# Half-group attention steps, and expert slots that return the finished sum: one joined change to a two-layer kernel

## The chip, the cores and the metric

The kernel runs on one core of one Trainium2 chip. The metric is the device time of one execution in microseconds (us), lower is better. The clock that TensorE is granted is given as a share of 2.4 GHz; 0.50 is 1.2 GHz.

## The reference

Two layers over x of 2 x 1024 tokens of 128 numbers. What is computed, cut to what matters here:

```python
# layer 0: attention with 16 heads of 8, then top-1 experts
q = x @ Wq;  latent = (x @ Wk + x @ Wv) @ W_down_kv
k = latent @ W_up_k;  v = latent @ W_up_v
scores = clip(clip((q . k) * scale, -1e4, 1e4) * exp(-1e-4 * |i - j|), -1e4, 1e4)
x = norm(x + softmax(scores) @ v @ Wo)
y = expert_out[expert_idx, pos] * (gate * keep)       # 8 experts, 256 slots each
x = norm(x + y)
# layer 1: linear attention (8 heads, chunks of 128), gated MLP, top-2 experts
h = rmsnorm(x) * attn_norm_w;  o = causal_linear_attention(h)
x1 = x + (rmsnorm(o) * attn_out_norm_w) @ Wo
x2 = x1 + (silu(g @ Wgate) * (g @ Wup)) @ Wdown       # g = rmsnorm(x1) * mlp_norm_w
x = norm(x + x2); out = norm(x + moe(x))              # 8 experts, 320 slots each, two per token
```

## The kernel before, in words

**Attention (`attention`, from line 140).** Queries and keys are split into three bf16 parts each and kept in a DRAM table; a group is four heads of one batch, there are NG = 8 groups, and the stack of a group (72 rows of parts, for queries and keys) is loaded into one of three buffers by 36 transfers (`load_rows`, L56). For each group three kinds of work are done.

- *Rows*: TensorE writes the scores of 128 queries against 512 keys into one of two banks `row` (`row_unit`, four matmuls over column strips, L416), and DVE multiplies by the decay and takes the maximum (L818). A group needs NA = 64 of them. The first group, ahead of the loop, uses 32 wide units of 1024 keys (L429, L790), which alternate between the two score buffers.
- *Negation*: when a group's maxima are there, DVE splits their negative into three bf16 parts (L824 to L836), TensorE turns them (L460), DVE copies them (L842), and SP stores them as three extra rows of the stack (`store_neg`, two transfers of 96 rows, L355). The scores then come out of TensorE with the maximum already subtracted.
- *Columns*: a score unit is 128 keys against 1024 queries of one head (75 rows of the stack, L416), ScalarE takes its exp (L638), POOL masks the diagonal (L719), and TensorE weighs the values in four quarters (`weigh`, L504) into `out_ps`. Blocks of keys behind the diagonal use the other half of the parts; a "late" unit does the diagonal blocks of two tiles a second time for that half (L642, L725, L515). A group has 36 units (NU).

`merge` writes out TensorE's order of one group: units, weighing turns, and between them the rows of the next group, spread so that they end `RESERVE` = 13 steps before the end; `run_groups` calls it for all groups. At the end of a group ScalarE copies `out_ps` (L625), TensorE turns it (L524), DVE divides (L849, L851).

**Behind attention.** `attention_output`, `layer_norm`, then `mixture` of layer 0. There DVE chooses the expert and the slot of each token, POOL gathers the rows of 16 tiles of slots by indirect DMA (L1673), TensorE turns them and runs up and down products of eight experts (L1371, L1385), DVE copies the results (L1601), POOL scatters all tiles behind all gathers (L1679) into a table that SP had cleared (`clear_tables`), SP reads it back (L1710), DVE adds gate x result to the token (L1630) and takes statistics, ScalarE normalises (L1454), POOL multiplies by the weights of the next norm (L1694), TensorE turns (L1411). The folding of the linear layer's weights (`fold_weights_products`, L1808 to L1817) stands between the last expert and those transpositions. Then `linear_attention`, `rms_norm` (with a load of its weights), `gated_mlp`, `layer_norm`, and `mixture` of layer 1 with 20 tiles and two slots per token.

Each of these functions ends with a barrier of all engines. In each, every engine takes its instructions in the written order.

Of the kernel before, what the change touches and what calls it, by code (L numbers as in the profile page):

```python
# [12 lines left out]
ALU = mybir.AluOpType  # L13
ACT = mybir.ActivationFunctionType
AX = mybir.AxisListType.X
# [24 lines left out]
TWO_ONES = float(np.array([0x3F803F80], np.uint32).view(np.float32)[0])  # L40
# [21 lines left out]
def host_constants():  # L62
# [17 lines left out]
        "c_column": np.ascontiguousarray(p[:, None].astype(np.float32)),  # L80
        "c_visit": np.ascontiguousarray(np.broadcast_to(np.arange(1, 2 * NT + 1, dtype=np.float32)[:, None], (P, 2 * NT, MAXT))),
# [41 lines left out]
RESERVE = 13  # L123
NEG_AFTER = 5
EARLY = 6
TURN_AT = 1
JUDGE_AT = 22


class Group:  # L130


    def __init__(self, k, turn=0):
        self.k, self.turn = k, turn
        self.third = k % 3
        self.n = k + 3 * turn
        self.round = k // 3 + turn


def attention(nc, mem, dram, io):  # L140
# [3 lines left out]
    with ExitStack() as ctx:  # L144
        sb, ps, sem = tools(nc, ctx)
        NU = SB * GH + SB // 2
        HALF = S // 2
        NA = SB * GH * 2
# [8 lines left out]
        top = sb("top", [P, 2, GH, SB, 2])  # L157
        neg = sb("neg", [P, GH, SB])
        neg_left = sb("neg_left", [P, GH, SB])
        neg_parts = sb("neg_parts", [P, NPART, GH, SB], BF16)  # L160
        ident_b = sb("ident_b", [P, P], BF16)
        neg_rows = sb("neg_rows", [GH * NPART * SB, P], BF16)
        o_t = sb("o_t", [P, S])
        recip = sb("recip", [P, SB, GH])
# [14 lines left out]
        def bf16_parts(tile):  # L179
# [6 lines left out]
                 [bf16_parts(spare[:, PARTS:2 * PARTS]), bf16_parts(whole[0].bitcast(BF16)[:, 0:PARTS])]]  # L186
# [27 lines left out]
        neg_chain, neg_turned, neg_copied = sem("neg_chain"), sem("neg_turned"), sem("neg_copied")  # L214
        neg_in = [sem(f"neg_in{i}") for i in range(3)]
# [5 lines left out]

        units = []
        for pair in range(SB // 2):
            units += [("tile", 2 * pair + k, h) for k in range(2) for h in range(GH)]
            units += [("late", pair, 0)]
        unit_at = {u: n for n, u in enumerate(units)}

        def first(g):
            return isinstance(g.n, int) and g.n == 0

        def run_groups(eng, body):

            body(None, Group(0), None, Group(1), 0, EARLY)
            body(Group(0), Group(1), None, None, EARLY, 0)
            for turn in range((NG - 2) // 3):
                for k, begin, early in ((1, 0, EARLY), (2, EARLY, EARLY), (3, EARLY, 0)):
                    body(Group(k, turn), Group(k + 1, turn), Group(k - 1, turn), Group(k + 2, turn), begin, early)  # L240
            body(Group(NG - 1), None, Group(NG - 2), None, 0, 0)

        NEGS = 2

        schedule = []
        for n, (kind, tile, h) in enumerate(units):
            schedule.append(("unit", n, 0))
            if n == TURN_AT:  # L250
                schedule.append(("turn", 0, 0))
            if kind == "tile" and tile and h:
                schedule += [("weigh", tile - 1, turn) for turn in ((0,), (1,), (2, 3))[h - 1]]
            if kind == "tile" and tile > 1 and tile % 2 and h == 0:
                schedule.append(("late", tile // 2 - 1, 0))
        tail = [("weigh", SB - 1, turn) for turn in range(4)] + [("late", SB // 2 - 1, 0)]
        def merge(begin, early):

            order, rows, later = [], list(range(begin, NA)), list(range(early))
            steps, count = schedule + tail, NA - begin
            spread = len(steps) - RESERVE
            for n, step in enumerate(steps):
                order.append(step)
                while rows and (count - len(rows)) * spread < count * (n + 1):
                    order.append(("row", rows.pop(0), 0))
                if n == spread - 1 + NEG_AFTER:
                    order.append(("neg", 0, 0))
                elif n > spread - 1 + NEG_AFTER and later:  # L270
                    order.append(("early", later.pop(0), 0))
            return order + [("early", n, 0) for n in later]

        orders = {(begin, early): merge(begin, early) for begin in (0, EARLY) for early in (0, EARLY)}

        finish_at = {key: key[0] + sum(kind == "row" for kind, _, _ in order[:order.index(("turn", 0, 0))])
                     for key, order in orders.items()}
        product_order = [(kind, tile) for kind, tile, turn in schedule + tail if kind == "late" or (kind == "weigh" and turn == 3)]
        product_order = [("tile" if kind == "weigh" else kind, tile) for kind, tile in product_order]
        NW = len(product_order)  # L280

        def used_tile(g, tile):
            if tile >= 2:
                return g.n * NW + product_order.index(("tile", tile - 2)) + 1
            return (g.n - 1) * NW + product_order.index(("tile", SB - 2 + tile)) + 1

        def used_late(g, pair):
            if pair >= 2:
                return g.n * NW + product_order.index(("late", pair - 2)) + 1
            return (g.n - 1) * NW + product_order.index(("late", SB // 2 - 2 + pair)) + 1  # L290

# [5 lines left out]
        def store_parts(sp, b, half, side, k, done):  # L297

            sp.wait_ge(part[b][k], 2 * half + side + 1)
            sp.dma_start(dram["parts"][side, half, k, b * (NG // B):(b + 1) * (NG // B), :, :, :].rearrange("g h r t -> (g h r) t"),  # L300
                         parts[b][half][:, side, k, :]).then_inc(done, 16)

        @block.sync
        def _(sp):
# [35 lines left out]
            with sp.If(sp.value_load(mem["clamps"][0:1, 0:1], min_val=0, max_val=1) == 0):  # L340
                def load_beside(g, ahead):


                    loads = [(half, side, a, k) for half in range(2) for side in range(2)
                             for a in range(NPART) for k in range(NPART)]
                    for n, (half, side, a, k) in enumerate(loads):
                        if g.n or n > 1:
                            sp.wait_ge(scored, g.n * NU + n * 2 // 3)
                        load_rows(sp, dram, stack[ahead.third], ahead.n, half, side, a, k, stacks_in[half][ahead.third])

                def store_neg(g):

                    sp.wait_ge(neg_copied, g.n + 1)
                    for half in range(2):
                        sp.dma_start(stack[g.third][KR:KR + NPART, half, 0, :, :].rearrange("k h (t c) -> k (h t) c", c=P),  # L355
                                     neg_rows[:, :]).then_inc(neg_in[g.third], 16)

                store_neg(Group(0))
                sp.wait_ge(rows_set[2], 1)
                for n in range(NG - 2):  # L360
                    load_beside(Group(n), Group(n + 2))
                    store_neg(Group(n + 1))
                store_neg(Group(NG - 1))
                for i in range(3):
                    sp.wait_ge(neg_in[i], (NG - 1 - i + 3) // 3 * NEGS * 16)

        @block.tensor
        def _(pe):
# [64 lines left out]

            for n in range(NA // 2):
                if n == JUDGE_AT:
                    pe.wait_ge(v_copied, 2 * SB)
                    pe.wait_ge(ones_in, 1)
                    pe.wait_ge(reached, 4)
                    pe.wait_ge(squared, 4)
                    pe.matmul(row[0:1, 1, 0:8], ones[:, :], extent[:, :], start=True, stop=True).then_inc(summed, 1)  # L440
                wide_row_unit(n)
            judged_first(pe)
            with pe.If(pe.value_load(mem["clamps"][0:1, 0:1], min_val=0, max_val=1) == 0):
                def row_unit(g, n):

                    tile, h, part = n // (2 * GH), n // 2 % GH, n % 2
                    if n == 0:

                        pe.wait_ge(stacks_in[0][g.third], (g.round + 1) * LOADS * 16)
                        if not first(g):  # L450
                            pe.wait_ge(neg_copied, g.n)
                    if not (first(g) and n < 2):
                        pe.wait_ge(row_done, g.n * NA + n - 1)
                    by_columns(row[:, n % 2, :], stack[g.third][0:KR, 0, 0, h, tile * P:(tile + 1) * P],
                               stack[g.third][0:KR, 0, 1, h, part * HALF:(part + 1) * HALF]).then_inc(row_ready, 1)

                def turn_neg(g):

                    pe.wait_ge(neg_chain, 6 * (g.n + 1))
# [1722 lines left out]
```

## Time and profile before

| | |
|---|---|
| median of 3 runs | 981.51 us (980.35 to 985.16) |
| the profiled execution | 978.61 us |
| its span, first to last instruction | 977.1 us |
| granted clock, mean over the span | 0.87 |
| PE (TensorE matmul) busy | 779.4 us, 80% |
| DVE busy | 635.4 us, 65% |
| ACT (ScalarE) busy | 467.1 us, 48% |
| POOL busy | 223.4 us, 23% |

PE is TensorE, ACT ScalarE, DVE VectorE, POOL GpSimd, SP the engine that issues most transfers. Busy shares are averages over stages with different limits, so that they say little by themselves; a stage is read by its stretch. A row of the timeline gives start, duration, engine, line, operation, the tiles out<-in with shapes, and in brackets the idle time before it with what ended it. A row that covers several instructions ends in their count; matmuls are pipelined, so that the distance between two starts is the time that one takes of the engine, and not its duration. A row of stretches gives start and end, its length, busy time of PE, PEld (weight loads), DVE, ACT and POOL with their instructions, the granted clock, the share of DMA and GB/s.

### The profile page before, as it was taken

The numbers are of one execution on the slowest core, as the hardware profiler recorded it, in microseconds if no ns is written. First come the engines' busy times: TensorE is split into PE (matmuls) and PEld (weight loads), VectorE is DVE, ScalarE is ACT, GpSimd is POOL, SyncE is SP. The second block draws the span as 40 slices with busy tenths as digits, with TensorE's granted clock in tenths as the row PEclk, the third lists the DMA queues.
The fourth block names the chain that finished last, engine by engine and source line by source line (L and its number), as shares of the span: only waits on it lengthen the run. The fifth ranks groups of instructions, "written<-read, shape, count | busy, mean of one in ns | idle before, by whom it ended". The sixth has DMA issues, their size and how long they took to land. (4 is left out here: it accounts for less than half of the span.)

```text
span 977.1 us, 25642 instructions
## 1 busy us (share of the span) xinstructions
PE 779.4 (80%) x10829; PEld 464.1 (47%) x10829; DVE 635.4 (65%) x1890; ACT 467.1 (48%) x689; POOL 223.4 (23%) x236
## 2 busy tenths in 40 slices
PE   6376999999999999998754957999996795128980
PEld 3101555555555555554442844666663363025760
DVE  3788879998988989890053252767777445762435
ACT  4520777777777777778631353333432322001223
POOL 3972121112121121212203724000000000007331
PEclk9555899999999999999975977999999796557995
DMA  5562312131313121000084116500000001002004
GB/s 184 146 191 85 69 28 70 28 75 30 74 31 72 32 69 36 5 3 5 5 270 131 45 56 213 166 2 1 1 2 1 3 1 44 0 1 54 25 25 135
DMA packets 46229, 58.95 MB, mean 60 GB/s; under 512 B 7540, under 2 KB 24893, under 8 KB 46112
## 3 DMA queue, kind: packets, MB, share of 16 engines
q1 hardware_dynamic: 42992, 51.47, 19.4%
q0 software_dynamic: 2304, 4.59, 1.7%
q8 instruction: 85, 1.39, 0.6%
q10 hardware_dynamic: 816, 1.23, 0.4%
q14 instruction: 32, 0.26, 0.1%
HBM read 42.07 MB, written 14.94 MB: 58 GB/s over the span
## 5 line engine op out<-in xcount | busy, mean ns | idle before, releaser
L818 DVE CUSTOM_DVE_ANT_0 junk<-row,rest 128x512 bf16<-128x512 f32 x448 | 294.1, 691 | 34.5 <-PE row L416 33.7
L638 ACT ACTIVATE prob<-score 128x1024 f32<-128x1024 f32 x256 | 253.1, 1026 | 85.2 <-PE score L416 84.9
L416 PE MATMUL score<-stack 75*32 75x128 bf16 (+3 forms) x3840 | 179.2, 298 | 9.3 <-ACT prob_late L642 7.2
L416 PE MATMUL row<-stack 72*32 72x512 bf16 x1792 | 178.3, 389 | 2.7 <-DVE top L818 1.5
L504 PE MATMUL out_ps<-prob,v_aug 128*32 128x256 f32 x2048 | 151.9, 381 | 0.0
L416 PEld LDWEIGHTS score<-stack 75*32 75x32 bf16 x3840 | 86.2, 97 | 78.8 <-ACT prob_late L642 16.7
L719 POOL TENSOR_SCALAR_AFFINE_SELECT prob<-prob 128x512 f32<-128x512 f32 x64 | 40.7, 636 | 271.5 <-ACT prob L638 271.5
L416 PEld LDWEIGHTS row<-stack 72*32 72x32 bf16 x1792 | 47.5, 95 | 62.5 <-DVE top L818 48.7
L504 PEld LDWEIGHTS out_ps<-prob,v_aug 128*32 128x32 f32 x2048 | 61.0, 111 | 30.1 <-issue 0.9
L1896 PE MATMUL outs<-vm_w,mixed 128*64 128x256 f32 x512 | 61.7, 381 | 1.8 <-issue 1.8
L1371 PE MATMUL up_ps<-rows_t,up_w 128*128 128x320 f32 (+1 forms) x192 | 61.5, 449 | 1.5 <-DVE rows_t L1588 1.2
L1666 POOL MEMSET ones<- 128x128 bf16 x2 | 0.4, 205 | 240.5 <-POOLq L1095 240.5
L429 PE MATMUL score<-stack 72*128 72x512 bf16 x64 | 32.9, 621 | 26.0 <-DMA stack<-parts_dram 13.7
L1673 POOL DMA_INDIRECT rows_in<-rows,owner x36 | 34.3, 954 | 80.5 <-DVE owner L1581 70.2
L1896 PEld LDWEIGHTS outs<-vm_w,mixed 128*64 128x64 f32 x512 | 41.9, 137 | 20.5 <-issue 8.1
L790 DVE CUSTOM_DVE_ANT_0 junk<-score,rest 128x1024 bf16<-128x1024 f32 x32 | 39.2, 1225 | 10.2 <-DVE top L790 5.2
L1980 ACT ACTIVATE squares<-outs 128x256 f32<-128x256 f32 x60 | 18.2, 389 | 57.4 <-PE outs L1896 57.4
L642 ACT ACTIVATE prob_late<-score 128x1024 f32<-128x1024 f32 x32 | 32.8, 1024 | 26.3 <-PE score L416 26.3
L1679 POOL DMA_INDIRECT results<-rows_out,owner x36 | 35.5, 985 | 39.7 <-DVE rows_out L1601 30.7
L725 POOL TENSOR_SCALAR_AFFINE_SELECT prob_late<-prob_late 128x1024 f32<-128x1024 f32 x32 | 35.0, 1092 | 38.7 <-ACT prob_late L642 38.7
L1371 PEld LDWEIGHTS up_ps<-rows_t,up_w 128*128 128x128 f32 x192 | 35.5, 205 | 14.1 <-issue 4.4
L1434 ACT ACTIVATE acted<-up_ps 128x320 f32<-128x320 f32 x32 | 14.0, 438 | 58.5 <-PE up_ps L1371 58.5
(307 smaller groups left out, 1122.1 us busy)
## 6 DMA issues: line engine op xcount, KB each, us to landing
stack<-parts_dram SPq DMA_DIRECT2D x288, 64.0 KB
parts_dram<-prob SPq DMA_DIRECT2D x12, 256.0 KB, 6.8
parts_dram<-stack SPq DMA_DIRECT2D x12, 256.0 KB, 4.0
results<-empty SPq DMA_DIRECT2D x12, 256.0 KB, 3.2
up_w<-in_L_ffn_w_dram SPq DMA_DIRECT2D x1, 2048.0 KB, 10.5
rows<-x_tok SPq DMA_DIRECT2D x8, 256.0 KB, 3.3
rows_in<-results SPq DMA_DIRECT2D x8, 256.0 KB, 4.1
up_w<-in_L_ffn_wg_dram SPq DMA_DIRECT2D x1, 2048.0 KB, 11.5
```

The costliest lines, as they stand in the source:

```text
L416: last = pe.matmul(out[c:c + 32, :], keys[:, c:c + 32], queries, start=True, stop=True)
L429: last = pe.matmul(score[n % 2][:, half * HALF:(half + 1) * HALF], stack[0][0:KR, 0, 0, h, tile * P:(tile + 1) * P], stack[0][0:KR, 0, 1, ...
L504: last = pe.matmul(out_ps[32 * h:32 * h + 32, at:at + S // 4], v_aug[g.third][:, tile, h, :], prob[tile % 2][:, h, at:at + S // 4], start= ...
L638: act.activation(prob[tile % 2][:, h, :], score[n % 2][:, :], ACT.Exp).then_inc(exped, 1)
L719: pool.affine_select(out=prob[tile % 2][:, :, at:at + P], in_=prob[tile % 2][:, :, at:at + P], compare_op=ALU.is_ge, fill=0.0, base=0, pat ...
L725: pool.affine_select(out=prob_late[tile % 2][:, :, :, :], in_=prob_late[tile % 2][:, :, :, :], compare_op=ALU.is_gt, fill=0.0, base=0, pat ...
L790: dve.tensor_tensor_reduce(junk[:, :, :].rearrange("p a t -> p (a t)"), score[n % 2][:, :], rest[:, S - P - tile * P:2 * S - P - tile * P] ...
L818: dve.tensor_tensor_reduce(junk[:, n % 2, :], row[:, n % 2, :], rest[:, at:at + HALF], 1.0, LOWEST, ALU.mult, ALU.max, top[:, 0, h, tile, ...
L1371: last = pe.matmul(up_ps[n % 2][j][:, 0:cap], w_up[:, j, e, c * P:(c + 1) * P], rows_t[:, e * cap:(e + 1) * cap], start=True, stop=True)
L1673: pool.indirect_dma_start(rows_in[:, t, :], None, rows[:, :], bass.IndirectOffsetOnAxis(owner[:, 1, t:t + 1], 0)).then_inc(r_in[t], 16)
L1679: pool.indirect_dma_start(results[:, :], bass.IndirectOffsetOnAxis(owner[:, 0, t:t + 1], 0), rows_out[:, t, :], None, bounds_check=K * T - ...
L1896: last = pe.matmul(out[c:c + HC], stationary[:, c:c + HC], moving, start=start, stop=stop)
```

## The change

Two changes are joined. In attention the loop goes over 16 steps, each half the queries of a group: a unit holds two heads x 512 queries, a step has 18 units, and one plan written out for all steps orders rows, units, products, loads and stores. Only the 32 rows of the first half group stand ahead of the loop (16 wide units). The maxima are stored without their sign (the extra rows of the keys hold -1), POOL splits them, the transposition goes through a score buffer, ScalarE copies it, and eight small transfers per step (12 rows each) store them. In the experts a token's row carries the shares of its eight experts behind its 128 numbers; a slot sends token + K x share x result, into a table that first holds the tokens; gathers and scatters alternate; the results are read straight into `y`; norm weights are multiplied into the next weights; folding goes between the experts. The diff, cut to its core:

```diff
+ROWS_AHEAD = 9
+ROWS_PER_UNIT = 1.81
+NEG_AFTER = 3
+PV_AFTER = 2
+        for step in range(NS):
+            for tile in range(SB):
+                units += [Unit(step, "tile", tile, j) for j in range(GH // 2)]
+                if tile % 2 and tile // ST == step % 2:
+                    units.append(Unit(step, "late", tile // 2, 0))
...
+            while len(rows) > NR * (NS - 1) - ROWS_AHEAD:
+                row()
+            for at, unit in enumerate(units):
...
+                for step in range(found, NS):
+                    if step * NR + NR <= (rows[0] if rows else NS * NR) and (
+                            step == unit.step or at >= ends.setdefault(step, at) + NEG_AFTER):
+                        plan.append(("high", step, ring))
+                        ring, found = ring + 1, step + 1
+                plan.append(("unit", unit, ring))
...
+                    waiting.append((at + PV_AFTER + 1, ("late", unit, 0)))
...
+                due += ROWS_PER_UNIT
+                if rows and due >= 1:
+                    row()
+                    due -= 1
...
+        def store_high(eng, step):
+            rows = NPART * ST
+            for half in range(2):
+                for h in range(GH):
+                    eng.dma_start(stack[step // 2 % 3][KR:KR + NPART, half, 0, h, step % 2 * HALF:(step % 2 + 1) * HALF]
+                                  .rearrange("k (t c) -> k t c", c=P),
+                                  high_rows[step % 2][h * rows:(h + 1) * rows, :]).then_inc(high_in[step % 2], 16)
...
-            for n in range(NA // 2):
+            for n in range(NR // 2):
...
+                def turn_high(step, ring):
+                    free(ring)
+                    pe.wait_ge(high_split, 4 * (step + 1))
+                    pe.transpose(score[ring % 2][0:GH * NPART * ST, 0:P // 2].bitcast(BF16),
+                                 high_parts[:, :, :, :], ident_b[:, :]).then_inc(scored, 1)
+                def score_unit(u, ring):
+                    third, begin = u.g % 3, u.side * HALF
+                    if u.kind == "tile" and u.tile == 0 and u.pair == 0:
+                        pe.wait_ge(stacks_in[1][third], (u.g // 3 + 1) * LOADS * 16)
+                        pe.wait_ge(high_in[u.side], (u.g + 1) * HIGHS * 16)
...
+            act.wait_ge(part[1][2], 4)
...
+                def copy_high(step, ring):
+                    act.wait_ge(scored, ring + 1)
...
+                    act.copy(high_rows[step % 2][:, :], score[ring % 2][0:GH * NPART * ST, 0:P // 2].bitcast(BF16)).then_inc(exped, 1)
+                    if step == 0:
+                        act.wait_ge(exped, ring + 1)
+                        store_high(act, 0)
...
-            pool.wait_ge(stored[0], 6 * 16)
-            pool.wait_ge(stored[1], 12 * 16)
-            pool.memset(stack[2][64:96, :, 1, :, :].bitcast(F32), TWO_ONES).then_inc(rows_set[2], 1)
...
-            clear_tables(sp, mem, 0)
...
-        gate = mem["gate"]
-        got = [rows_in[:, 0:NT, :], rows_t[:, 0:NT * D].rearrange("p (t d) -> p t d", d=D)][0:K]
+        got = [mem["y"], rows_t[:, 0:NT * D].rearrange("p (t d) -> p t d", d=D)][0:K]
...
+            def down(q):
+                e, tile, a, b = parts_of[q]
...
+                if q >= 2:
+                    pe.wait_ge(out_in, q - 1)
...
+                    if folding and e and c == 0:
+                        fold_weights(pe, mem, folding, e - 1)
+                    if folding and e < E and c == 1:
+                        turn_weights(pe, mem, folding, e)
...
-            if folding:
-                fold_weights_products(pe, mem, folding)
...
+                dve.scalar_tensor_tensor(rows_out[a:b, tile, :], down_ps[q % 2][a:b, 0:P], rows_in[a:b, tile, D + e:D + e + 1],
+                                         rows_in[a:b, tile, 0:D], ALU.mult, ALU.add).then_inc(out_in, 1)
...
+            if folding:
+                scale_weights(dve, mem, folding)
...
-                for k in range(K):
-                    step_y(*[dve.scalar_tensor_tensor(y[:, t, :], got[k][:, t, :], gate[:, k, t:t + 1],
-                                                      (x, y)[k][:, t, :], ALU.mult, ALU.add) for t in of])
+                if layer == 1:
+                    of_c = slice(4 * c, 4 * c + 4)
+                    step_y(dve.tensor_tensor(y[:, of_c, :], y[:, of_c, :], got[1][:, of_c, :], ALU.add))
...
+            gathers(0, tiles_upto(AHEAD))
+            pool.wait_ge(based, 16 * K * (NT // 4))
+            for e in range(E):
+                gathers(tiles_upto(e + AHEAD), tiles_upto(e + AHEAD + 1))
+                for t in range(e * cap // P, (e + 1) * cap // P):
+                    pool.wait_ge(out_in, done_at[t])
...
+            for c in range(NT // 4):
+                for k in range(K):
+                    sp.dma_start(results_p[k][:, 4 * c:4 * c + 4, :], x[:, 4 * c:4 * c + 4, :]).then_inc(based, 16)
+            sp.wait_ge(share_in if layer == 0 else share2_in, 1)
+            sp.dma_start(rows_p[:, :, D:D + E], share[:, :, :]).then_inc(share_stored, 16)
...
-            dve.wait_ge(loaded, 16)
             for t in range(NT):
-                dve.scalar_tensor_tensor(h_tok[:, t, :], y[:, t, :], inv[:, t:t + 1], w_row[:, :],
-                                         ALU.mult, ALU.mult).then_inc(normed, 1)
+                dve.tensor_scalar(h_tok[:, t, :], y[:, t, :], inv[:, t:t + 1], None, ALU.mult).then_inc(normed, 1)
...
+def scale_weights(dve, mem, fold):
+    dve.wait_ge(mem["linear_in"], LINEAR_LOADS)
+    for n in "qkvo":
+        w, k = mem[f"w_{n}"], int(n != "o")
+        dve.tensor_scalar(w[:, :, :], w[:, :, :], mem["norm_w"][:, k:k + 1], None, ALU.mult).then_inc(fold["scaled"], 1)
```

## Rows read from the trace of the kernel before

**Rows 1.** Stretches: busy time of each engine, granted clock, share of DMA, GB/s.

```profile
87.20:93.80 6.60, 3.82 (x25) 0.79 (x26) 4.94 (x18) 0.00 (x0) 0.98 (x4) 0.50 0.13 28
93.80:146.10 52.30, 50.89 (x1033) 27.86 (x1033) 40.37 (x125) 36.01 (x36) 9.46 (x12) 0.89 0.23 49
...
198.20:247.20 49.00, 48.06 (x1073) 27.57 (x1076) 44.28 (x137) 36.50 (x37) 9.86 (x13) 1.00 0.25 53
...
444.40:482.40 38.00, 34.67 (x808) 18.48 (x800) 0.78 (x2) 34.72 (x37) 9.46 (x12) 1.00 0.01 3
...
530.00:565.20 35.20, 34.19 (x206) 28.62 (x207) 6.40 (x21) 12.29 (x32) 24.31 (x26) 0.92 0.16 44
565.20:573.80 8.60, 7.72 (x58) 6.46 (x57) 1.15 (x3) 6.97 (x29) 2.79 (x3) 1.00 0.33 100
...
958.50:977.10 18.60, 0.00 (x0) 0.00 (x0) 14.04 (x70) 8.84 (x26) 2.52 (x2) 0.50 0.51 136
```

**Rows 2.** Timeline ahead of the loop, DVE and POOL.

```profile
44.08 1.23 DVE L790 CUSTOM_DVE_ANT_0 junk<-score,rest 128x1024 bf16<-128x1024 f32 x1 [0.17 <-DVE top L790]
...
45.48 1.22 DVE L790 CUSTOM_DVE_ANT_0 junk<-score,rest 128x1024 bf16<-128x1024 f32 x1 [0.17 <-DVE top L790]
...
64.11 4.22 POOL L680 TENSOR_TENSOR prob<-prob_late,prob 128x1024 bf16<-128x1024 f32 x2
...
81.74 3.50 POOL L692 MEMSET stack<- 32x4096 f32 x1 [13.40 <-DMA parts_dram<-prob]
...
85.30 0.72 POOL L695 MEMSET v_aug<- 128x736 f32 x1
```

**Rows 3.** Timeline of the loop where rows and units alternate.

```profile
166.41 0.61 PE L416 MATMUL score<-stack 75*32 75x384 bf16 x12
...
166.63 0.69 DVE L818 CUSTOM_DVE_ANT_0 junk<-row,rest 128x512 bf16<-128x512 f32 x1
...
166.85 0.39 PE L416 MATMUL row<-stack 72*32 72x512 bf16 x4
...
167.07 0.61 PE L504 MATMUL out_ps<-prob,v_aug 128*32 128x256 f32 x8
...
167.29 0.69 DVE L818 CUSTOM_DVE_ANT_0 junk<-row,rest 128x512 bf16<-128x512 f32 x1
```

**Rows 4.** Timeline of the last group, and its last transpositions.

```profile
452.92 1.02 ACT L642 ACTIVATE prob_late<-score 128x1024 f32<-128x1024 f32 x1 [0.20 <-PE score L416]
...
461.77 1.02 ACT L642 ACTIVATE prob_late<-score 128x1024 f32<-128x1024 f32 x1 [0.20 <-PE score L416]
...
483.50 1.09 PE L524 MATMUL out_ps<-ident,o_t 128*128 128x128 f32 x8 [1.13 <-ACT o_t L625]
```

**Rows 5.** Timeline of the first stores of the negated maxima and the first score.

```profile
89.42 1.78 SPq L355 DMA_DIRECT2D stack<-neg_rows  x2
...
93.81 1.04 PE L416 MATMUL score<-stack 75*32 75x512 bf16 x8 [0.26 <-DMA stack<-neg_rows]
```

**Rows 6.** A stretch in which the granted clock changes.

```profile
103.00:106.00 3.00, 3.00 (x48) 1.51 (x44) 1.66 (x5) 1.02 (x1) 0.00 (x0) 0.62 0.20 46
```

**Rows 7.** Timeline behind attention: loads, scaling, returns, norms.

```profile
515.28 3.26 SPq L1781 DMA_DIRECT2D norm_w<-ttn_attn_out_norm_w_dram  x1
...
565.86 0.74 DVE L1797 TENSOR_SCALAR w_o<-w_o,norm_w 128x1024 f32<-128x1024 f32 x1
...
573.83 1.14 DVE L1630 SCALAR_TENSOR_TENSOR y<-rows_in,gate,x_tok 128x128 f32<-128x128 f32 x4 [7.23 <-DMA rows_in<-results]
...
578.08 1.65 ACT L1454 ACTIVATE h_tok<-y,norm_shift,norm_scale 128x128 f32<-128x128 f32 x4 [1.27 <-DVE norm_shift L1646]
...
591.54 0.59 ACT L1467 COPY h_t<-norm_ps 128x512 f32<-128x512 f32 x1 [1.79 <-PE norm_ps L1411]
...
761.40 4.29 DVE L1755 SCALAR_TENSOR_TENSOR h_tok<-y,inv,w_row 128x128 f32<-128x128 f32 x16 [1.87 <-DMA w_row<-n_L_attn_mlp_norm_w_dram]
...
952.42 0.98 POOL L1679 DMA_INDIRECT results<-rows_out,owner  x1 [0.30 <-issue]
```

More of the change, by code:

```diff
@@ L243, in attention @@
[L243 to L290, printed above, removed]
+        class Unit:
+            def __init__(self, step, kind, tile, pair):
+                self.step, self.kind, self.tile, self.pair = step, kind, tile, pair
+                self.g, self.side = step // 2, step % 2
+                self.diagonal = kind == "tile" and tile // ST == self.side
+                self.turn = step * SB + tile if kind == "tile" else self.g * ST + tile
@@ new lines, in attention @@
+        plan = planned()
+        ring_of = {unit: ring for kind, unit, ring in plan if kind == "unit"}
+        high_ring = {step: ring for kind, step, ring in plan if kind == "high"}
+        tile_units = {unit.turn: unit for unit in units if unit.kind == "tile" and unit.pair == GH // 2 - 1}
+        late_units = {unit.turn: unit for unit in units if unit.kind == "late"}
+        products = [unit for kind, unit, turn in plan if kind == "late" or (kind == "weigh" and turn == 1)]
+        weighted_at = {unit: n + 1 for n, unit in enumerate(products)}
@@ L293, in judged_first @@
+        step_weighted = {step: max(weighted_at[u] for u in products if u.step == step) for step in range(NS)}
+        HIGHS = 2 * GH
         def judged_first(eng):
@@ L340, in _, with load @@
             with sp.If(sp.value_load(mem["clamps"][0:1, 0:1], min_val=0, max_val=1) == 0):
[L341 to L365, printed above, removed]
+                def load(g, n, ring):
+                    half, side, a, k = n // (LOADS), n // (LOADS // 2) % 2, n // NPART % NPART, n % NPART
+                    if g == 2 and n == 0:
+                        sp.wait_ge(rows_set[2], 1)
+                    sp.wait_ge(scored, ring + 1)
+                    load_rows(sp, dram, stack[g % 3], g, half, side, a, k, stacks_in[half][g % 3])
+                ring = 0
+                for kind, what, n in plan:
+                    if kind == "unit":
+                        ring = n
+                    elif kind == "load":
+                        load(what, n, ring)
+                    elif kind == "high" and what:
+                        sp.wait_ge(exped, n + 1)
+                        store_high(sp, what)
+                for i in range(2):
+                    sp.wait_ge(high_in[i], NG * HIGHS * 16)
         @block.tensor
@@ L554, in _ @@
[L554 to L555 removed]
+                pe.wait_ge(ident_cast, 1)
+                pe.wait_ge(values_set, 6)
+                for kind, what, n in plan:
+                    if kind == "row":
+                        row_unit(what)
+                    elif kind == "high":
+                        turn_high(what, n)
+                    elif kind == "unit":
+                        score_unit(what, n)
+                    elif kind == "weigh":
+                        weigh(what, n)
+                    elif kind == "late":
+                        weigh_late(what)
+                    elif kind == "turn":
+                        turn_out(what)
@@ new lines, in _ @@
+                stage(0)
+                for kind, what, n in plan:
+                    if kind == "unit":
+                        mask(what, n)
+                        if what is units[per_step // 2]:
+                            pool.wait_ge(stored[0], 6 * 16)
+                            pool.wait_ge(stored[1], 12 * 16)
+                            pool.wait_ge(masked, ST)
+                            pool.wait_ge(mask_late, ST // 2)
+                            pool.memset(stack[2][64:96, :, 1, :, :].bitcast(F32), MINUS_ONES).then_inc(rows_set[2], 1)
+                            pool.wait_ge(rows_set[2], 1)
+                    elif kind == "stage":
+                        stage(what)
+                    elif kind == "found" and what:
+                        split_maxima(pool, what)
@@ L874, in attention_general @@
+                maxima(0)
+                split_maxima(dve, 0)
+                for kind, what, _ in plan:
+                    if kind == "row":
+                        row_unit(what)
+                    elif kind == "found" and what:
+                        maxima(what)
+                    elif kind == "finish":
+                        finish(what)
 def attention_general(nc, mem, dram, io):
```

701 lines of the change are left out of this document (312 added, 389 removed).

## The prediction

> **What bounds the kernel now.** I read the stretches of the whole kernel first. The attention loop runs from 93.8 to 482.4 us, 40% of the span. In a group that also prepares the next one TensorE is busy 48.1 of 49.0 us, the other engines less; in the last group, which prepares nothing, it is busy 34.7 of 38.0 us [rows 1]. The reader is to see three limits. Ahead of the loop DVE alone works, one wide row unit each 1.40 us (44.08 to 45.48) [rows 2]. In the loop TensorE never rests: the four matmuls of a row take 0.22 us (166.85 to 167.07), a score unit 0.44 us (166.41 to 166.85), a weighing turn as much, and DVE takes a row in 0.66 us (166.63 to 167.29), so that a row and one other item keep both engines full [rows 3]. In the last group ScalarE sets the pace, nine exps in 8.85 us, 0.98 us each [rows 4]. Behind the loop the expert stretch of layer 0 is TensorE's (34.2 of 35.2 us), the folding of the weights lies in the 8.6 us in which the results return, and the last 18.6 us have no TensorE at all [rows 1].
>
> **Start of the loop.** 32 wide units become 16, since only the first half group is needed: 16 x 1.40 = 22.5 us less on DVE [rows 2]. But the loop can't start when DVE is done (near 65 us). POOL's last subtraction ends at 64.11 + 4.22 = 68.3, and ScalarE now waits for it; then come three pairs of fills of v_aug, the first of them today at 85.30 for 0.72 us, all together 2.2 us, for which TensorE waits [rows 2]. The memset of stack 2, 81.74, which stood ahead of them, moves into the loop. So the transposition comes at 71, its copy at 71.6, eight stores on ScalarE's queue at 0.4 us take to 74.8, and 2.4 us to landing give 77.2; the stores of the second batch are still running (they end at 81.7 by POOL's memset), so I add 1 us. First scores at 78 instead of 93.8: **-16 us** (bounds -18 and -10).
>
> **The loop.** TensorE's items before: 288 score units, 256 weighing turns and 32 late ones at 0.436 us, 448 rows and 64 transpositions at 0.218 us [rows 3], 363 us. The loop took 391 us from the first score at 93.81 [rows 5] to the last transpositions, 483.50 + 1.09 [rows 4]. The 28 us between are: clock 0.50 until about 105 us (about 6) [rows 6], the last group at ScalarE's pace (38 against 33, 5), and some 17 us over seven groups with rows, 2.4 each, for the drain at each group's end and DVE. After: units, turns and transpositions are as many, rows are 512 - 32 = 480, with 16 small transpositions: 370.5 us. The cold stretch stays, 6. The last 23 units have no rows and go at ScalarE's 0.98 against TensorE's 0.91, 1.7. No drain: products lie two units behind, and halves of out_ps alternate. DVE has 480 x 0.655 us + 16 maxima and 16 divisions of about 0.9 together, 329 us of the 341 in which rows are made. The nearest case is the group of 198.2 to 247.2 (49.0 us, TensorE sum 47.1, DVE sum 45): 4%, drain included [rows 1]; I take 5 us (2 to 13) for the coupling of the two.
>
> **The new wait.** A step is 18 units and needs 32 rows. At 1.81 rows a unit with 9 rows ahead, the last row of the next step falls behind the 13th unit, and the transposition is three units later, behind the 16th. Two units are then left in the first three steps; the lead grows 0.6 rows a step, so three are left in the next three, then four, then five and six. A unit lasts 1.29 us (0.436 + 0.474 for turns + 1.81 x 0.218), so the cover is 2.6, 3.9, 5.1, 6.4 us. What must fit: ScalarE ends its exp (0.45) and copies (0.35, bounded by DVE's 0.22 copy of twice the rows and the 0.6 of a full one), 0.1 to SP, seven issues ahead of the last, and its landing. Before, two stores took 1.78 us to issue and the second landed before the score at 93.81, 3.3 us behind its issue near 90.5 [rows 5]; each had 96 rows, the new ones have 12. Issue of one: 0.39 (the next loads of the stack) to 0.74; landing 1.8 to 3.3; I take 0.39 and 2.4, nearer to the small transfers. Sum 0.9 + 2.7 + 2.4 = 6.0 us. TensorE waits 3.4, 2.1 and 0.8 us at three boundaries each: **19 us** (bounds 7 and 48). Behind that waiting score unit stand all rows and products, so DVE and ScalarE wait with it. SP's own loads lie ahead of the stores but are short. POOL's split of the maxima (four small operations, 1 to 2 us, behind a mask of at most 1.1) fits in the three units. Loop sum 370.5 + 6 + 1.7 + 5 + 19 = 402, less 1 for a half group in the last copy and transpositions, against 391: **+10 us**.
>
> **Layer 0's experts.** Folding moves between the experts. Its TensorE work, 7.7 us busy in the return stretch [rows 1], was hidden there; among the experts it is on the path. Less overlapped waiting I take **+5.5** (4 to 7.7). It needs all linear weights scaled at the first expert. Today they are issued at 512 to 515.28, the last issue being held 3.26 us [rows 7], and land by about 525. Behind four more stores and the share store (2048 pieces of 32 bytes) they land near 531; four scalings of 0.74 us [rows 7] on DVE end at 534, TensorE arrives at 531.5: **+3** (0 to 10), with DVE's copy of the second expert's rows behind it. Gathers wait for the share store too: share is ready at 516, gathers start at 524.9, so nothing, up to 5 if it lands late. Scatters now follow each piece, so the last one leaves 1.1 instead of 2.6 us behind TensorE, **-1.5**; rows of 2 KB instead of 512 bytes return faster, **-0.9** (0 to 2). The tail, 573.83 to 592.1, 18.3 us [rows 7], loses four groups of gate additions (1.14 to 1.6 each) and the weight product on POOL (0.7 in front of the last transposition, and what it slows DVE by): DVE's chunk is then some 1.6 us of statistics, ScalarE's 2.45 (1.65 for four tiles [rows 7], a root and a copy), hence 1.9 + 3 x 2.45 + 2.8 = 12 us, **-6.3**. Together -0.2.
>
> **Norm and layer 1.** The norm weight's load in front of the MLP, a wait of 1.87 us [rows 7], goes: **-2**. Scaling the gate weights hides under the 165 us of linear attention. Clearing the tables (eight stores on SP) hides now and its loss is nothing; the eight base stores and the share store lie under the 55 us of routing. At the end three scatters followed expert 7, the last at 952.42 [rows 7]; by pieces it leaves near 949.6, **-2.8**. Return: **-0.7**. The last stretch, 18.6 us [rows 1], loses eight additions in chunks 0 and 1 and four in 2 and 3, against one addition of 0.6 us: chunks of 2.5 us on DVE, 4 x 2.5 + 1.6 + 3.0 = 14.7, **-3.9**. A down product now waits for the copy of two pieces before, 0.1 to 0.3 us at some experts: **+1**. Together -6.4.
>
> **Sum.** -16 + 10 - 0.2 - 2 - 6.4 = -14.6 us. The profiled execution took 978.61 us, 1.5 more than its span, so it would take 964; the median of the runs is 2.9 higher, so I forecast **967 us**.
>
> **Rivals.** (1) The stores of the maxima are late: issue 0.74 and landing 3.3 make the chain 9.4 us and the waits 6.8, 5.5, 4.3, 3.0, 1.7 us at three boundaries each, 64 us at most; a middle of 0.6 and 2.8, 7.9 us, gives 5.3, 4.0, 2.8, 1.5 at three boundaries each and 0.3 behind, 41 us: 967 + 22 = 989. It decides from a chain of 7.2 us, where waits of 33 us eat the gain. For it: today's stores took 0.89 each. Against: an eighth of the rows. 0.22. (2) The waits are hidden, because stalls on DVE already stretch the units: 967 - 19 = 948. Against it stands the even pitch of TensorE [rows 3]. 0.15. (3) Layer 0 is later than thought: share and linear weights cost 10 instead of 3, folding 7.7: 976. 0.12. (4) The clock falls at the boundary waits. The row of 103 to 106 us shows 0.62, so the return to 2.4 GHz came some 11 us after the first score, with all work before at 1.2 [rows 6]; a fall costs up to 5.7 us, three to six falls 6 to 34, 985 in the middle. In the loop no wait of before is over 2 us, and the clock stays 1.00. 0.08. The Trainium skill, "TensorE: Matmul & The Clock Gate", section "HAM oscillation — how this bites in real kernels", says that TensorE's waits for transfers can throttle it anew in every iteration; by that rule the forecast becomes this rival's time. No row here shows a wait of that kind in the loop.
>
> **Chances and range.** Forecast 0.43, the rivals as given. A difference under 0.5%, 4.9 us, can't be told from none in this kernel. Faster: the forecast, (2), (3) mostly, 0.64; same 0.14 (edges of 1, 3 and 4); slower 0.22, from (1) and part of (4). The range 947 to 994 holds (2) and the middle of (1); the forecast alone is 958 to 976.
>
> **What would show it.** Right: first exp of the loop near 79 us; score units waiting for the stores of the maxima, 3 us at the first three boundaries and none after the ninth; no idle stretch of DVE at group ends; folding transpositions between experts and an expert stretch near 41 to 44 us; last stretches 12 and 15 us. Wrong: units of clearly more than 1.29 us between boundaries, granted clock under 1.00 in the loop, or gathers that wait for the share store.

## The result and the profile after

The changed kernel takes 1020.11 us (median of 10 runs, 1015.91 to 1028.63) against 982.21 us (977.25 to 985.16, 10 runs) for the kernel before: ratio 1.0393, 95% interval 1.0361 to 1.0424. It is 38 us slower, where 967 us and a gain had been forecast. The profiled execution has a span of 1021.3 us, 44.2 more than before.

**Where the time went.** Four landmarks split the spans. "Behind attention" runs from the last transposition of attention's output to the end.

| stretch | before | after | difference |
|---|---|---|---|
| start to the loop's first score unit | 93.81 | 82.27 | -11.5 |
| loop, to the end of the last transpositions | 390.8 | 460.7 | +69.9 |
| behind attention | 492.5 | 478.3 | -14.2 |

The loop's stretches of the changed kernel come first: a step with a long wait, and two steps late in the loop without loss (columns as in [rows 1]).

```profile
238.40:271.30 32.90, 29.19 (x481) 14.72 (x481) 22.48 (x70) 19.10 (x21) 3.45 (x8) 0.84 0.15 39
...
392.60:417.70 25.10, 24.26 (x609) 15.65 (x609) 22.23 (x70) 19.02 (x20) 8.97 (x14) 1.00 0.21 52
417.70:443.20 25.50, 24.22 (x461) 12.76 (x461) 22.18 (x69) 19.02 (x22) 2.40 (x7) 1.00 0.22 50
```

A step is half a group. Two late ones, 50.6 us with two short waits of 0.8 us in them, are no faster than a group of before, 49.0 [rows 1]. The disturbed one takes 32.9 us, and its granted clock is 0.84. What disturbs it stands in its timeline, here SP, ScalarE and TensorE at the boundary of step 5:

```profile
238.40 0.26 ACT L658 COPY high_rows<-score 48x128 bf16<-48x128 bf16 x1
...
238.69 5.92 SPq L316 DMA_DIRECT2D stack<-high_rows  x8
244.65 17.13 SPq L56 DMA_DIRECT2D stack<-parts_dram  x12
```

```profile
238.13 0.24 PE L491 MATMUL score<-ident_b,high_parts 128*48 128x128 bf16 x1
...
239.11 0.61 PE L532 MATMUL out_ps<-prob,v_aug 128*32 128x256 f32 x8
...
240.41 0.61 PE L532 MATMUL out_ps<-prob,v_aug 128*32 128x256 f32 x8
...
241.50 0.39 PE L443 MATMUL row<-stack 72*32 72x512 bf16 x4
241.72 0.61 PE L532 MATMUL out_ps<-prob,v_aug 128*32 128x256 f32 x8
245.77 1.05 PE L443 MATMUL score<-stack 75*32 75x512 bf16 x8 [3.44 <-issue]
246.57 0.67 PE L443 MATMUL row<-stack 72*32 72x512 bf16 x4
...
249.13 0.67 PE L443 MATMUL row<-stack 72*32 72x512 bf16 x4
```

These rows show two losses. First, SP starts the stores at once (238.69, 0.03 us behind the copy) but needs 5.92 us for eight issues, 0.74 us each. The last one's issue begins near 243.9, the data are there by 245.77. From transposition to release the chain is 245.77 - 238.13 = 7.6 us; three units cover 4, and TensorE stands 3.44 us. The profile calls the wait "issue", time for which it shows no releaser. What the unit waits for in the code at that place is the semaphore of the stores, and SP's row shows them under way; at the last boundary (521.89) the profile itself names `stack<-high_rows` as the releaser. Second, behind the wait the four matmuls of a row take 0.67 instead of 0.39 us: the granted clock has fallen.

```profile
246.60:255.50 8.90, 8.90 (x88) 4.08 (x84) 4.74 (x13) 4.04 (x4) 0.00 (x0) 0.50 0.17 33
```

For 8.9 us TensorE never rests, at 0.50, 1.2 GHz, with a pitch of 2.56 us for each unit with its products and two rows (246.57 to 249.13), where 1.30 us (239.11 to 240.41) was enough. This repeats at each boundary up to 371 us. The last column is the time behind the release in which the granted clock is 0.50:

| boundary, us | wait, us | at 1.2 GHz behind it, us |
|---|---|---|
| 82.27 | 4.96 | already low, until 91.9 |
| 119.17 | 9.93 | 10.3 (it fell within the wait, at 112.4) |
| 152.94, 183.73 | 4.53, 4.71 | 3.4, 6.8 |
| 214.64, 245.77, 278.63 | 3.08, 3.44, 3.38 | 6.8, 10.0, 10.2 |
| 310.26, 340.01, 371.35 | 1.80, 2.06, 1.84 | 6.8, 10.2, 6.8 |
| 399.97, 425.09, 521.89 | 0.81, 0.82, 1.62 | none |

Waits inside the loop (from 119.17 on) sum to 38.0 us, time at the low clock behind them to 71.4 us. At a pitch of 2.56 against 1.30 us about half of that time is lost, 35 us.

The boundary of 119.17 has a cause of its own. SP may load stack 2 only after a memset that POOL now makes within step 0; sixteen loads of 64 KB pile up and are issued in one burst straight ahead of the stores:

```profile
103.54 5.53 SPq L56 DMA_DIRECT2D stack<-parts_dram  x16
109.11 6.13 SPq L316 DMA_DIRECT2D stack<-high_rows  x8
```

The copy that they needed was done at 106.29 + 0.26. They left 2.5 us late, and TensorE was released 3.9 us behind the end of their issue, with 1 MB of loads ahead of them that moved at some 90 GB/s (105.5 to 117 us).

### The profile page after: what moved, and what is told of

Same layout as the page of the kernel before. It is cut to its first block and busy times, and to the rows that moved or that the text cites. A ratio compares the mean times of both kernels' runs of the same rounds, so it can differ in the third digit from the quotient of the medians.

```text
span 1021.3 us, 26167 instructions
## 1 busy us (share of the span) xinstructions
PE 796.1 (78%) x10933; PEld 483.7 (47%) x10933; DVE 631.9 (62%) x1866; ACT 475.5 (47%) x706; POOL 229.7 (22%) x288
## 5 line engine op out<-in xcount | busy, mean ns | idle before, releaser
L848 DVE CUSTOM_DVE_ANT_0 junk<-row,rest 128x512 bf16<-128x512 f32 x480 | 317.6, 691 | 113.6 <-PE row L443 113.0
L645 ACT ACTIVATE prob<-score 128x1024 f32<-128x1024 f32 x256 | 260.5, 1028 | 149.5 <-PE score L443 148.2
L443 PE MATMUL score<-stack 75*32 75x128 bf16 (+3 forms) x3840 | 193.3, 313 | 46.7 <-issue 42.1
L443 PE MATMUL row<-stack 72*32 72x512 bf16 x1920 | 208.1, 417 | 4.2 <-DVE top L848 2.3
L532 PE MATMUL out_ps<-prob,v_aug 128*32 128x256 f32 x2048 | 170.6, 408 | 0.1
L443 PEld LDWEIGHTS score<-stack 75*32 75x32 bf16 x3840 | 95.7, 102 | 110.0 <-issue 63.9
L443 PEld LDWEIGHTS row<-stack 72*32 72x32 bf16 x1920 | 56.0, 101 | 74.1 <-DVE top L848 50.3
L532 PEld LDWEIGHTS out_ps<-prob,v_aug 128*32 128x32 f32 x2048 | 69.2, 118 | 38.2 <-issue 11.1
L1891 PEld LDWEIGHTS outs<-vm_w,mixed 128*64 128x64 f32 x512 | 41.9, 137 | 20.5 <-issue 8.1
L650 ACT ACTIVATE prob_late<-score 128x1024 f32<-128x1024 f32 x32 | 32.9, 1027 | 16.3 <-PE score L443 16.1
L848 DVE DVE_READ_ACCUMULATOR2_ANT top<- 128x1 f32 x480 | 39.9, 83 | 0.0
L456 PE MATMUL score<-stack 72*128 72x512 bf16 x32 | 16.4, 622 | 28.0 <-DVE top L820 14.3
```

The source lines that it names most:

```text
L443: last = pe.matmul(out[c:c + 32, :], keys[:, c:c + 32], queries, start=True, stop=True)
L532: last = pe.matmul(out_ps[32 * h:32 * h + 32, at:at + QT], v_aug[u.g % 3][:, u.tile, h, :], weights_of[u.turn % 4][:, h, at - u.side * HAL ...
L645: act.activation(weights_of[u.turn % 4][:, h:h + GH // 2, :], score[ring % 2][:, :].rearrange("p (h c) -> p h c", h=GH // 2), ACT.Exp).the ...
L650: act.activation(prob_late[u.turn % 2][:, :, :, :], score[ring % 2][:, :].rearrange("p (k h c) -> p k h c", k=2, h=GH), ACT.Exp).then_inc( ...
L848: dve.tensor_tensor_reduce(junk[:, n % 2, :], row[:, n % 2, :], rest[:, at:at + HALF], 1.0, LOWEST, ALU.mult, ALU.max, top[:, h, tile, par ...
L1891: last = pe.matmul(out[c:c + HC], stationary[:, c:c + HC], moving, start=start, stop=stop)
```

## Experiments

**One part alone.** Two kernels: attention as before with the rest as after, and the reverse.

> Attention as before; layer 0, norm and layer 1 as after the change. By the two traces the part behind the attention loop went from 491.7 us (485.4 to 977.1) to 479.6 us (541.7 to 1021.3), 12 us less. If that is the change's own doing and independent of the attention, this kernel takes 982.2 - 12 = 970 us (965 to 974), and the whole loss lies in the attention. If instead the gain behind the loop came from what the late loop let finish earlier (weights and constants already landed), this kernel is within 4 us of the kernel before, 978 to 983.

Measured: 969.55 us (968.23 to 972.44), ratio 0.9855, interval 0.9811 to 0.9900.

> Attention as after the change; layer 0, norm and layer 1 as before. If the two parts are independent: 1020.1 + 12 = 1032 us (1027 to 1037). If the gain behind the loop came from the late loop: about 1020 to 1024.

Measured: 1042.68 us (1040.52 to 1047.59), ratio 1.0598, interval 1.0544 to 1.0653. So the part behind attention is a gain of 1.5% by itself, and all the loss is attention's. The first kernel came out as expected if the parts are independent; the second is 6 us above the range of either expectation. The sum isn't clean: -13.8 and +59.4 give +45.6, and the joined kernel lost 38. The trace of the second kernel is 19.7 us longer than that of the joined one: 17.6 us behind attention (495.9 against 478.3), 4.3 ahead of the loop (first score unit at 86.55 instead of 82.27), and 2.2 less in the loop. Its copy of the first maxima comes at 75.42 instead of 72.21 us; why the same program ahead of the loop is 3 us later stays open.

**The issue of the stores.** The first units of a step read only half 0 of the stack. They now wait for its four stores alone. One semaphore of each side becomes two, one for each half (GH is four stores, HIGHS all eight); the diff is cut:

```diff
-        high_in = [sem(f"high_in{i}") for i in range(2)]
+        high_in = [[sem(f"high_in{i}_{half}") for half in range(2)] for i in range(2)]
...
-    pe.wait_ge(high_in[u.side], (u.g + 1) * HIGHS * 16)
+    pe.wait_ge(high_in[u.side][0], (u.g + 1) * GH * 16)
+if u is first_of_half1[u.step]:
+    pe.wait_ge(high_in[u.side][1], (u.g + 1) * GH * 16)
```

> After the change, but the first score unit of a step waits only for the four stores that it reads (half 0 of the stack), and the first unit that reads half 1 waits for the other four. The eight issues take 5.92 us, so the chain to the first unit is 3.0 us shorter. Theory A (issue cost of 0.74 us each sets the waits of 1.8 to 9.9 us at the first ten boundaries, and each wait also costs some 3.5 us at the low clock): waits fall from 40 to some 17 us, the clock falls at three to five boundaries instead of nine, and the kernel takes 975 to 990. Theory B (the low clock is not tied to the waits): only the waits fall, 1020 - 23 = 997. Theory C (the waits come from the transfers' landing behind the loads of the stack, not from their issue): the first four stores land no earlier than the load ahead of them, and the time is 1010 or more.

Measured: 972.12 us (970.17 to 974.79), ratio 0.9868, interval 0.9820 to 0.9915: 48 us better than the changed kernel for splitting one wait, and 3 us better than the lower end of theory A's range. The third boundary shows the arithmetic, the first row here SP's, the second TensorE's:

```profile
145.22 5.91 SPq L318 DMA_DIRECT2D stack<-high_rows  x8
```

```profile
149.33 0.61 PE L446 MATMUL score<-stack 75*32 75x512 bf16 x8 [1.53 <-issue]
149.76 0.40 PE L446 MATMUL row<-stack 72*32 72x512 bf16 x4
```

The wait is 1.53 instead of 4.53 us, the 3.0 us of four issues, and behind it rows stay at 0.40 us. Waits in this loop sum to 8.96 + 1.53 + 1.76 = 12.3 us (26 less), time at the low clock to 12.4 + 6.8 = 19.2 us (52 less, worth 26 us). Together 52 us; the loop is 50 us shorter, and it ends 51 us earlier. The clock fell at two boundaries, where theory A had three to five. Theory B, waits alone, would have been 997; theory C, landing behind the loads, falls for all boundaries but the one with the burst, whose wait shrank by 1 us only (9.93 to 8.96).

**The clock by itself.** Here all waits for the stores stay, but TensorE works through them at matmuls that nobody needs, written where the next unit overwrites them. (The wait for that buffer, `free`, is moved ahead of them.) The diff, cut:

```diff
+FILL = [0, 46, 22, 22, 15, 16, 16, 9, 10, 9, 4, 0, 0, 0, 0, 0]
...
+    for n in range(FILL[u.step]):
+        by_columns(out[:, 0:HALF], stack[third][0:KR, 0, 0, n % GH, 0:P],
+                   stack[third][0:KR, 0, 1, n % GH, 0:HALF])
     pe.wait_ge(high_in[u.side], (u.g + 1) * HIGHS * 16)
```

> After the change, with matmuls of no use (the columns of a row unit, 0.22 us at 2.4 GHz) put in front of each of the first eleven boundary waits, as many as fill the wait measured there: 46, 22, 22, 15, 16, 16, 9, 10, 9, 4. They write to the score buffer that the next unit overwrites; the output is unchanged. Theory A (the stretches at 1.2 GHz behind the waits, 70 us in all at twice the pitch, cost 35 us on top of the waits): 985 to 992 us with the clock at 1.00 in the loop. Theory B (in those stretches something else sets the pace, the low clock costs nothing of its own): 1017 to 1025.

Measured: 994.40 us (990.93 to 996.29), ratio 1.0095, interval 1.0061 to 1.0129. Its loop:

```profile
134.00:490.00 356.00, 350.25 (x7746) 196.94 (x7742) 289.46 (x898) 256.90 (x272) 79.68 (x147) 1.00 0.16 39
```

The clock is 1.00 at every boundary in it, and the kernel is 26 us faster with the same chain of stores: the low clock has a price of its own, apart from the wait. The time is 2 us above theory A's range: of the 35 us 9 did not come back. The traces place most of them. The loop starts as before (82.16), but the low clock of the start lasts until 97.1 instead of 91.9, some 2.6 us; 3.4 us are still spent at the low clock behind a rest of 2.09 us of waiting at 123.75, worth 1.7; the part behind attention is 2.3 us longer. Fillers that overran the waits may be the others; that is not shown.

**The burst of loads.** The loads of stack 2 are put behind the first stores.

```diff
-                ring = 0
+                ring, deferred = 0, []
...
+    elif kind == "load" and deferred is not None:
+        deferred.append((what, n))
     elif kind == "high" and what:
         sp.wait_ge(exped, n + 1)
         store_high(sp, what)
+        if deferred is not None:
+            for group, number in deferred:
+                load(group, number, ring)
+            deferred = None
```

> After the change, but the sixteen or so loads of stack 2 that the queue of SP holds back for the memset of stack 2 and then issues in one burst just ahead of the first step's stores (103.54 to 109.07 us; the stores follow from 109.11, and the unit waits 9.93 us, until 119.17) are issued behind those stores. If the burst is what makes this boundary 5 us worse than the next two (4.53 and 4.71 us), the wait falls to 4.5 us and the kernel takes 1020 - 5 = 1015 us, a little less if the stretch at the low clock shrinks. If the first boundary is long for another reason, the wait stays near 9.9 and the time at 1020.

Measured: 1025.50 us (1022.53 to 1028.27), ratio 1.0424, interval 1.0372 to 1.0475. The wait did fall, from 9.93 to 4.67 us, so the burst is the cause of these 5.3 us, but the time did not fall with it. Time at the low clock behind the waits sums to 72.8 us, no less than the 71.4 above: it fell behind this boundary (10.3 to 7.5) and rose behind the next two (3.4 and 6.8 us became 9.2 and 9.8). In the trace the loop is 2.6 us shorter, but its first score unit comes 1.3 us later, and the part behind attention, the same program, takes 3.3 us more. As a test of the price of the burst it is inconclusive.

**Mended versions.** Both mends and the transposition one unit earlier (NEG_AFTER 2 instead of 3):

> After the change with three mends: the first unit of a step waits for the four stores of half 0 alone (972.1 us by itself), the burst of loads stands behind the first step's stores, and the transposition of the maxima comes one unit earlier. Theory (issue of the stores, burst and clock are the whole loss): the boundary of 8.96 us falls to 0 to 2 us and with it some 5 us at the low clock, the falls near 176 us go, loop -15 us: 955 to 962 us, 2% below the kernel before. Rival (the loop's own pace, not the boundaries, is what is left against the old loop, so that waits turn into waits of another kind): 968 to 973, no gain on the half 0 mend.

Measured: 957.13 us (952.57 to 959.64), ratio 0.9720, interval 0.9668 to 0.9773. No score unit in the loop waits over 0.9 us any more. But the loads, all behind the stores, are now late for the rows, and the clock is low from 129.5 to 136.3 us:

```profile
131.29 0.59 PE L452 MATMUL row<-stack 72*32 72x512 bf16 x1 [5.87 <-issue]
```

Two variants place the loads otherwise: eight ahead of the stores, or all.

```diff
-    elif kind == "load" and deferred is not None:
+    elif kind == "load" and deferred is not None and n >= 8:
```

> As the mended kernel of 957.1 us, but only the loads of stack 2 from the ninth on stand behind the first step's stores; eight go ahead of them. There the loads, all put behind, made a row unit wait 5.87 us for the stack (until 131.29 us) and the clock fall until 137.7. The loads move at some 95 GB/s in this stretch, so eight of 64 KB take 5.5 us of transfer: the row unit's wait shrinks to about 1 us, the stores land some 3 us later, which the two units of cover take in part (a wait of 0 to 3 us). If both waits fall under 2 us: 957 - 6 to 8 = 950. If the sum of both only moves from one place to the other: 955 to 959.

Measured: 958.28 us (953.46 to 960.25), ratio 0.9750, interval 0.9728 to 0.9772. In its trace one wait of 2.83 us is left, with 3.4 us at the low clock behind it, and the loop ends 7.6 us earlier than in the kernel of 957.1 us. The runs as a whole don't show that; 950 was not reached.

> The split of the stores into halves and the transposition one unit earlier, all loads of stack 2 in their old place ahead of the first step's stores. The waits of 1.53 and 1.76 us of the kernel of 972.1 us and its fall of the clock near 176 us go (worth 3.3 + 3.5 = 7 us), the first boundary stays near 7.6 us of waiting (8.96 less one unit): 963 to 967. If instead the put-off burst was the whole gain from 972.1 to 957.1: 970 or more.

Measured: 962.32 us (958.36 to 966.51), ratio 0.9795, interval 0.9751 to 0.9839, just under the expected range: the wait of the burst is 6.58 us, all others are gone. From 972.1 us the earlier transposition thus brought some 10 us. Whether the place of the loads brings more is not shown: the medians of the three versions lie within 5.2 us, the intervals of this one and of the 957.1 us kernel overlap, and the two loops end within 0.5 us of each other (475.7 and 476.2), since one trades a wait of 6.58 us for one of 5.87. All three beat both kernels.

## Why the prediction was wrong

**Start of the loop, -16 forecast, -11.5 measured.** The copy of the maxima came at 72.21 (forecast 71.6). Then ScalarE's eight issues took 6.68 us, where 3.2 were forecast:

```profile
72.50 6.68 ACTq L316 DMA_DIRECT2D stack<-high_rows  x8
```

The score unit followed 3.1 us behind their end, at 82.27 instead of 78.

**The step that failed: "Issue of one: 0.39 ... to 0.74 ...; I take 0.39".** The choice leaned on size. The row of the same kind of transfer, on-chip memory to on-chip memory, stood in [rows 5]: two stores of 96 rows in 1.78 us, 0.89 each. The first of them was a slow one (0.96). The fourteen after them in the kernel before took 0.70 to 0.76 us each, the last pair for example:

```profile
440.19 1.45 SPq L355 DMA_DIRECT2D stack<-neg_rows  x2
```

With an eighth of the rows the next one still starts 0.74 us later, so the rows saved nothing. The 0.39 belonged to loads from device memory. The landing, taken as 2.4, was 1.9 (243.9 to 245.77). With these values the chain is 7.6 us, not 6.0: above the 7.2 from which rival 1 was said to decide. Rival 1 named 41 us of waits for its middle chain of 7.9; the loop has 38.0 where 19 were forecast. 5.3 of them have another cause, which the prediction set aside with "SP's own loads lie ahead of the stores but are short": at the first boundary they are the burst of 5.53 us.

**The step that was missing: a wait was priced at its length.** The low clock stood as rival 4, at 0.08, as if it excluded rival 1. It is its consequence: all nine waits of 1.80 us and more after the start were followed by 1.2 GHz. The two add up: 989 plus the upper end of rival 4, 34 us, is 1023; measured 1020. That this comes so near is in part luck: it was nine falls of some 3.9 us, not six of 5.7. In the prediction the rise of chance for (1) should have carried (4) with it, and the range ended at 994 because it did not. The rule cited there from the Trainium skill, "TensorE: Matmul & The Clock Gate", section "HAM oscillation — how this bites in real kernels", agrees with the trace: waits for transfers throttled TensorE anew at nine boundaries in a row, 71.4 us at 1.2 GHz.

**The loop's pace.** Units at 1.29 us, the steady gain from no drain, and DVE's coupling of 5 us: the late steps take 25.1 and 25.5 us with all loads and rows and a wait of 0.8 us each, 24.1 us on average without such waits in the kernel with four stores awaited (199.57 to 464.88, eleven steps), against 370.5 / 16 = 23.2 by the sum of items and 23.5 with the 5 us. That is some 10 us more over the loop than forecast, and means that the new order of the loop gains little by itself (16 x 24.1 = 386 against 390.8 us; in the version with eight loads first, whose one wait and low clock cost some 4.5 us, the loop took 390.2); nearly all its gain is the earlier start. The account of the loop: forecast +10, waits 19 more, low clock 35, and a rest of 6, the pace and what the smaller terms saved, measured +70.

**Behind attention, -8.6 forecast,** -10.3 measured in the kernel that changes only this part, which is the best comparison, since its loop ends within 0.01 us of the one before:

| stretch | before | part alone | after | forecast of the difference |
|---|---|---|---|---|
| first gather to last scatter, layer 0 | 43.1 | 46.9 | 46.2 | +7 |
| to the last h_t of layer 0 | 23.5 | 17.9 | 17.9 | -7.2 |
| to the first h_t of layer 1 | 171.6 | 168.5 | 168.5 | -2 |
| first gather to last scatter, layer 1 | 74.8 | 72.8 | 72.2 | -1.8 |
| to the end | 24.7 | 20.5 | 22.2 | -4.6 |

Each term has its sign, and all but the first nearly their size; the folding with its late linear weights cost 3 to 4 instead of 7 us. The -14.2 us of the joined kernel holds some chance: the same program behind attention takes 478.3 us there and 479.6 to 483.5 us in the seven other traces that have it. The linear weights, forecast 3 us late, were hardly late at all: DVE scaled them from 588.09 on, and TensorE waited 0.51 us for the fourth. Two stretches not in the table differ by chance more than by the change: loop end to first gather (40.4, 41.4 and 40.2 us) and layer 1 from its last h_t to its first gather (111.4, 111.6 and 108.7).

```profile
588.09 0.74 DVE L1789 TENSOR_SCALAR w_q<-w_q,norm_w 128x1024 f32<-128x1024 f32 x1
...
590.88 0.48 PE L1799 MATMUL norm_ps<-ident,w_q 128*128 128x128 f32 x1 [0.51 <-DVE w_o L1789]
...
629.37 0.98 POOL L1683 DMA_INDIRECT results<-rows_out,owner  x1 [0.30 <-issue]
...
647.25 0.59 ACT L1466 COPY h_t<-norm_ps 128x512 f32<-128x512 f32 x1 [0.52 <-PE norm_ps L1415]
```

The last scatter and the last h_t answer to these of before, the second in [rows 7] (591.54):

```profile
568.00 0.98 POOL L1679 DMA_INDIRECT results<-rows_out,owner  x1 [0.30 <-issue]
```

ScalarE's chunks come each 2.3 to 2.8 us (637.62, 639.91, 642.68, 645.38), as forecast with 2.45. Rivals 2 and 3 (hidden waits, a later layer 0) were refuted: the waits were there, and the experts of layer 0 cost 3 to 4 us more than before, not the 7 of the forecast or more.

## What to carry to other kernels

A DMA's issue is priced by its kind and number, not its bytes: take the row of the same kind (source, target and pieces), and multiply. Which of these three sets the price no run here separates. A wait of TensorE in front of a loop's step is priced at its length plus half of the time at 1.2 GHz behind it, here nearly as much again (38 and 35 us); so two rivals of which one causes the other are added, not chosen between. When a change splits one transfer into many, let each consumer wait only for the pieces that it reads, and look at what the same queue issued just ahead.

## What the runs showed of the hardware

- Issue of one transfer on SP in the changed kernel (medians): 0.27 us for loads of 64 KB from device memory (0.30 in the burst), 0.53 us for stores of 256 KB to it, 0.70 us for 3 KB from on-chip to on-chip memory, with 0.74 us from one start to the next. In the kernel before 24 KB from on-chip to on-chip took 0.70 to 0.96 us. On ScalarE's queue the 3 KB took 0.73 us, the first 1.35.
- The granted clock of TensorE fell to 1.2 GHz behind every wait in the loop of 1.76 us and more (nine in the changed kernel, two in that with four stores awaited), and behind none of 0.82, 1.53 and 1.62 us. Time at 1.2 GHz was 3.4 to 12.4 us and did not follow the length of the wait: 3.4 behind 4.53, 10.2 behind 2.06 us, in both without a rest of TensorE.
- Behind 16 loads of 64 KB on its queue a 3 KB store released TensorE 3.9 us after the end of its issue, otherwise about 1.1 us after it (244.65 to 245.77). Whether the order of the queue or the busy memory delayed it no run separates.
